# Stages that begin by sequence instead of after the whole stage before, with VectorE's first operations moved ahead

### What does this kernel compute?

```python
x = ln(x + rope_attention(x))       # stage 0
x = ln(x + top2_experts(x))         # stage 1
x = ln(x + latent_attention(x))     # stage 2
x = ln(x + channel_mix(x))          # stage 3: r * (relu(xk @ Wk)**2 @ Wv), xk and xr mix each row with the one before
x = ln(x + sigmoid_attention(x))    # stage 4: q, k, v = x * sign(.), sigmoid(4 * scores) under a causal mask
x = ln(x + top2_experts(x))         # stage 5
x = ln(x + linear_attention(x))     # stage 6: (q k^T) v with no softmax, computed as q (k^T v)
x = ln(x + mlp(x))                  # stage 7: relu(x @ W1 + b1) @ W2 + b2
```

### What was edited?

For the stages 3, 4, 6 and 7 the wait in enter on the stage before is left out on all engines. In its place each first use waits for what it needs: the X of its own sequence, and for shared banks and buffers the event of the stage before that frees them. Besides this, VectorE's first operations of stages 4, 6 and 7 are taken out of its loop for sequence 0 and issued from the tail of the stage before, ahead of that stage's last write of X. For stage 4 there are two parts: the clearing of V, lo and V of sequence 0 go ahead of the write of X of sequence 14, and the copy of Q goes ahead of that of sequence 15.

```diff
 def copy_in(c, e, act, s, par, rows):
+    act.wait_ge(rows.sem, rows.at(s))
...
 # SigmoidAttention.pe
+            pe.wait_ge(self.before.e["x"].sem, self.before.e["x"].at(s))
+            if s == 0:
+                pe.wait_ge(self.before.e["gated"].sem, self.before.e["gated"].at(B - 2))
...
             if n == 0:
                 pe.wait_ge(e["ks"].sem, e["ks"].at(s))
+                if s == 0:
+                    pe.wait_ge(self.before.e["gated"].sem, self.before.e["gated"].at(B - 1))
...
 # SigmoidAttention.act, weights
+            elif n == 0:
+                act.wait_ge(self.before.e["res"].sem, self.before.e["res"].at(B - 1))
...
 # SigmoidAttention: round_lo, values and q_copy become methods
+    def dve_first(self, dve, part):
+        c = self.c
+        if part == 0:
+            dve.memset(c.V[:, :, :, :, HD:HD + 1].rearrange("p a t h o -> p (a t h) o"), 0.0).then_inc(self.cleared, 1)
+            self.round_lo(dve, 0)
+            dve.wait_ge(self.cleared, 1)
+            self.values(dve, 0)
+        else:
+            self.q_copy(dve, 0)
...
 # ChannelMix.pe, front
+            if s == 0:
+                pe.wait_ge(self.before.e["res"].sem, self.before.e["res"].at(B - 1))
...
 # ChannelMix.dve
         def last_tail(s, par):
+            self.after.dve_first(dve, 0)
             norm_write(c, e, dve, s - 1)
             tail(s, par)
+            self.after.dve_first(dve, 1)
             norm_write(c, e, dve, s)
...
 # ChannelMix, LinearAttention and Mlp: GpSimd before xres, and VectorE before res
+            pool.wait_ge(self.before.e["x"].sem, self.before.e["x"].at(s))
...
-            if begun(s - 1):
-                dve.wait_ge(e["x"].sem, e["x"].at(s - 1))
+            last = self.before.e["x"] if s == 0 else e["x"]
+            dve.wait_ge(last.sem, last.at((s - 1) % B))
...
 # LinearAttention.pe, before the products into banks 2 and 3
+            elif s == 0:
+                pe.wait_ge(self.before.e["res"].sem, self.before.e["res"].at(B - 1))
...
 # LinearAttention.act, before xT
+            elif s == 0:
+                act.wait_ge(self.before.e["zlo"].sem, self.before.e["zlo"].at(B - 1))
+                act.wait_ge(self.before.e["acc"].sem, self.before.e["acc"].at(B - 1))
...
 # LinearAttention
+    def dve_first(self, dve):
+        self.rows_bias(dve, 0, 0)
...
             own_blocks(s, par)
             residual(s, par)
+            self.after.dve_first(dve)
             norm_write(c, e, dve, s)
...
 # Mlp.pe, front
+            if s < 2:
+                pe.wait_ge(self.before.e["res"].sem, self.before.e["res"].at(B - 2 + s))
...
 # Mlp.act, before xT
+            elif s == 0:
+                act.wait_ge(self.before.e["kv_ps"].sem, self.before.e["kv_ps"].at(B - 1))
...
 # Mlp
+    def dve_first(self, dve):
+        self.relu(dve, 0, 0)
...
 # Experts.dve
-        pipeline(dve, front, step, lambda s, par: norm_write(c, e, dve, s))
+        def last_tail(s, par):
+            self.after.dve_first(dve)
+            norm_write(c, e, dve, s)
+
+        pipeline(dve, front, step, last_tail)
...
 # enter
+        BY_SEQUENCE = (3, 4, 6, 7)
...
-                else:
+                elif n not in BY_SEQUENCE:
                     eng.wait_ge(phases[n - 1][1].e["x"].sem, phases[n - 1][1].e["x"].at(done))
```

More of the change, by code:

```diff
@@ L70, in pipeline, with copy_in @@
     tail(B - 1, (B - 1) % 2)
-def copy_in(c, e, act, s, par):
+def copy_in(c, e, act, s, par, rows):
+    act.wait_ge(rows.sem, rows.at(s))
     if begun(s - 2):
@@ L972, in act, with round_lo @@
                     weights(k, j)
+    def dve_first(self, dve, part):
[7 more added lines that the diff above has]
+            self.q_copy(dve, 0)
+    def round_lo(self, dve, s):
+        c, e, w = self.c, self.e, self.w
+        dve.wait_ge(e["hi"].sem, e["hi"].at(s))
+        if s > 0:
+            dve.wait_ge(e["kst_ps"].sem, e["kst_ps"].at(s - 1))
+        for j in range(2):
+            dve.scalar_tensor_tensor(c.lo[:, j], c.O[:, 1, 0:L], w["sqk"][:, j:j + 1], c.hi[:, j].bitcast(F32),
+                                     ALU.mult, ALU.subtract).then_inc(e["lo"].sem, 1)
@@ new lines, in values @@
+    def values(self, dve, s):
+        c, e, w = self.c, self.e, self.w
+        dve.wait_ge(self.before.e["x"].sem, self.before.e["x"].at(s))
+        if s >= 3:
+            dve.wait_ge(e["pv"].sem, e["pv"].at(s - 3))
+        dve.tensor_tensor(c.V[:, s % 3, :, :, 0:HD], c.X[:, s].rearrange("p t (h d) -> p t h d", d=HD),
+                          w["sv"][:].rearrange("p (h d) -> p h d", d=HD).unsqueeze(1).broadcast_to((P, T, NH, HD)),
+                          ALU.mult).then_inc(e["v"].sem, 1)
@@ L975, in dve, with q_copy @@
+    def q_copy(self, dve, s):
+        c, e = self.c, self.e
+        dve.wait_ge(e["qst_ps"].sem, e["qst_ps"].at(s))
+        if s >= 2:
+            dve.wait_ge(e["p2"].sem, e["p2"].at(s - 2))
+        dve.tensor_copy(c.QS[:, s % 2].rearrange("p g l -> p (g l)"),
+                        c.A[:].rearrange("p b n -> p (b n)")).then_inc(e["qs"].sem, 1)
     def dve(self, dve):
         c, e, w = self.c, self.e, self.w
[L978 to L998, removed]
@@ L1000, in residual @@
         def residual(s):
             dve.wait_ge(e["ctx_ps"].sem, e["ctx_ps"].at(s))
-            if s > 0:
-                dve.wait_ge(e["x"].sem, e["x"].at(s - 1))
+            last = self.before.e["x"] if s == 0 else e["x"]
+            dve.wait_ge(last.sem, last.at((s - 1) % B))
             dve.tensor_tensor(c.res[:], c.O[:, 1, L:2 * L].rearrange("p (t d) -> p t d", t=T), c.X[:, s], ALU.add)\
@@ L1006, in residual @@
             norm_stats(c, e, dve, s)
-        dve.memset(c.V[:, :, :, :, HD:HD + 1].rearrange("p a t h o -> p (a t h) o"), 0.0).then_inc(self.cleared, 1)
-        dve.wait_ge(self.cleared, 1)
         for k in range(self.first, self.last + 1):
             for j in range(6):
[L1012 to L1016, removed]
+                if j == 5 and 1 <= k + 2 < B:
+                    self.round_lo(dve, k + 2)
+                    self.values(dve, k + 2)
+                if j == 2 and 1 <= k + 1 < B:
+                    self.q_copy(dve, k + 1)
                 if j == 3 and self.live(k - 1):
@@ L1109, in first @@
         def first(s, par):
-            copy_in(c, e, act, s, par)
+            copy_in(c, e, act, s, par, self.before.e["x"])
             front(s, par)
@@ L1309, in step @@
             if has_front:
-                copy_in(c, e, act, k + 1, 1 - par)
+                copy_in(c, e, act, k + 1, 1 - par, self.before.e["x"])
             middle(k, par)
@@ L1317, in act, with rows_bias @@
         pipeline(act, first, step, tail)
+    def dve_first(self, dve):
+        self.rows_bias(dve, 0, 0)
+    def rows_bias(self, dve, s, par):
+        e, w = self.e, self.w
+        dve.wait_ge(e["kv_ps"].sem, e["kv_ps"].at(s))
+        if begun(s - 2):
+            dve.wait_ge(e["g_ps"].sem, e["g_ps"].at(s - 2))
+        for t in range(T):
+            dve.tensor_tensor(w["kv"][:, par, t], self.banks(par)[2 + t][:, 0:2 * P], w["bkv"][:], ALU.add)\
+               .then_inc(e["kv"].sem, 1)
     def dve(self, dve):
         c, e, w = self.c, self.e, self.w
[L1322 to L1328, removed]
         def own_blocks(s, par):
@@ L1356, in step @@
                 own_blocks(k - 1, 1 - par)
-            middle(k, par)
+            if k > 0:
+                self.rows_bias(dve, k, par)
             if has_tail and begun(k - 2):
@@ L1473, in act, with relu @@
         pipeline(act, first, step, lambda s, par: None)
+    def dve_first(self, dve):
+        self.relu(dve, 0, 0)
+    def relu(self, dve, s, par):
+        e, w = self.e, self.w
+        dve.wait_ge(e["h_ps"].sem, e["h_ps"].at(s, 2))
+        if begun(s - 2):
+            dve.wait_ge(e["y_ps"].sem, e["y_ps"].at(s - 2))
+        for j in range(2, 4):
+            dve.tensor_scalar(w["h"][:, par, j], self.banks(par)[3][:, (j - 2) * L:(j - 1) * L], w["b1"][:, j:j + 1],
+                              0.0, ALU.add, ALU.max).then_inc(e["hd"].sem, 1)
     def dve(self, dve):
         c, e, w = self.c, self.e, self.w
[L1478 to L1484, removed]
         def tail(s, par):
@@ L1500, in step @@
         def step(k, par, has_tail, has_front):
-            middle(k, par)
+            if k > 0:
+                self.relu(dve, k, par)
             if has_tail and begun(k - 2):
@@ L2592, in build @@
         N_MADE = 29
+        BY_SEQUENCE = (3, 4, 6, 7)
+        for n in range(3, 8):
+            phases[n][1].before = phases[n - 1][1]
+            phases[n - 1][1].after = phases[n][1]
         phases[0][1].rest = loaded["x"], 16 * len(loads["x"])
```

### Where does the old version spend its time?

How to read it: one execution, slowest core, us unless ns; L and a number is a source line. 1 busy time by engine, 2 the same in 40 slices (tenths; PEclk the granted TensorE clock), 3 DMA queues, 4 the chain that set the end, 5 groups by cost and what they waited for, 6 DMA issues and landing times.

```text
span 1524.9 us, 32393 instructions
## 1 busy us (share of the span) xinstructions
PE 1276.0 (84%) x11776; PEld 1020.7 (67%) x11776; DVE 947.9 (62%) x2545; ACT 745.7 (49%) x1338; POOL 606.4 (40%) x957
## 2 busy tenths in 40 slices
PE   4899999996179669999999864899959999998797
PEld 3666666665079546777776543666649999996586
DVE  3577777755348456887778377333326666656766
ACT  1355556542134234666665343688835455553332
POOL 0044444431734454765554433477730101102333
PEclk8699999975579767999999678799969999998989
DMA  7300000000122100010000000000000000000001
GB/s 267 95 2 2 2 2 2 2 2 1 46 66 80 39 21 11 9 60 2 2 2 2 1 1 1 1 2 2 2 1 1 2 1 2 1 2 1 1 21 36
DMA packets 32686, 30.25 MB, mean 20 GB/s; under 512 B 4673, under 2 KB 29329, under 8 KB 31889
## 3 DMA queue, kind: packets, MB, share of 16 engines
q1 hardware_dynamic: 30480, 23.98, 5.0%
q0 software_dynamic: 2048, 4.20, 1.0%
HBM read 17.95 MB, written 10.22 MB: 18 GB/s over the span
## 4 chain that ended last, share of the span: by engine, by line
PE 61%; DVE 12%; POOL 11%; issue 9%; ACT 4%; DMA 2%; SPq 0%; POOLq 0%; DVEq 0%; ACTq 0%
PE O L1662 8%; PE S L378 7%; PE A L332 4%; PE O L442 4%; PE O L2142 3%; POOL rstd L177 2%; PE S L1644 2%; POOL probs L813 2%; PE S L1646 2%; PE S L1645 2%; PE S L368 2%; PE A L354 2%; POOL X L820 2%; PE O L446 2%; PE A L355 2%
## 5 line engine op out<-in xcount | busy, mean ns | idle before, releaser
L237 POOL TENSOR_SCALAR_AFFINE_SELECT probs<-probs 128x512 f32<-128x512 f32 (+1 forms) x192 | 151.7, 790 | 363.3 <-ACT probs L583 363.3
L583 ACT ACTIVATE probs<-S 128x1024 f32<-128x1024 f32 x192 | 196.8, 1025 | 164.4 <-PE S L378 164.2
L695 DVE TENSOR_REDUCE nm<-S 128x4 f32<-128x1024 f32 x128 | 156.2, 1220 | 61.5 <-PE S L378 60.0
L1730 ACT ACTIVATE probs<-S,eb 128x256 f32<-128x256 f32 x256 | 107.6, 473 | 117.8 <-PE S L1646 117.8
L173 POOL TENSOR_TENSOR ve<-mv,eps 128x2 f32<-128x2 f32 x112 | 22.0, 197 | 354.9 <-DVE mv L165 354.9
L1662 PE MATMUL O<-ew,probs 128*128 128x128 f32 x1024 | 138.1, 278 | 0.3 <-ACT probs L1730 0.2
L1662 PEld LDWEIGHTS O<-ew,probs 128*128 128x128 f32 x1024 | 125.3, 192 | 5.2 <-ACT probs L1730 3.5
L378 PEld LDWEIGHTS S<-KS,QS 32*128 32x128 f32 x1024 | 75.8, 195 | 58.9 <-issue 58.9
L378 PE MATMUL S<-KS,QS 32*128 32x256 f32 (+1 forms) x1024 | 112.6, 320 | 0.0
L378 PE MATMUL S<-QM,KS 32*128 32x256 f32 (+1 forms) x1024 | 106.8, 309 | 2.0 <-DVE QM L718 1.2
L1877 DVE SCALAR_TENSOR_TENSOR probs<-O,sc,probs 128x128 f32<-128x128 f32 x224 | 68.3, 346 | 63.1 <-PE O L1662 58.3
(11 more groups left out here) (380 smaller groups left out, 3271.7 us busy)
## 6 DMA issues: line engine op xcount, KB each, us to landing
ew<-in_w SPq DMA_DIRECT2D x2, 2048.0 KB
moe_rows<-zeros SPq DMA_DIRECT2D x1, 2944.0 KB, 11.8
probs<-moe_rows SPq DMA_DIRECT2D x23, 128.0 KB, 2.6
ew<-in_w SPq DMA_DIRECT2D x2, 1024.0 KB
out<-X SPq DMA_DIRECT2D x16, 128.0 KB, 1.8
moe_made<-ctx_sb SPq DMA_DIRECT2D x12, 128.0 KB, 1.8
moe_made<-ctxT SPq DMA_DIRECT2D x11, 128.0 KB, 1.8
probs<-in_spread SPq DMA_DIRECT2D x1, 1024.0 KB, 5.1
```

Source lines behind the costliest of these rows:

```text
L237: pool.affine_select(block, block, [[0, heads], [1, P]], ALU.is_ge, 0.0, base=0, channel_multiplier=-1)\
L583: act.activation(c.probs[:, n].rearrange("p b g l -> p b (g l)"), c.S[:, 1], ACT.Exp, scale=self.scale)\
L695: dve.tensor_reduce(c.nm[:, 1, 2 * pr:2 * pr + 2, 2 * u:2 * u + 2], c.S[:, 0].rearrange("p b (g k) -> p b g k", g=2), AX.X, ALU.max, negat ...
L1730: act.activation(w["h"][:, x % 2, j], c.S[:, x % 2, bank, col:col + L], ACT.Relu, bias=w["b1"][:, x * self.NJ + j:x * self.NJ + j + 1]).th ...
```

### What were the times without the change?

| | us |
|---|---|
| median of 3 runs | 1522.17 (1520.83 to 1523.34) |
| the profiled execution's own time | 1526.61 |
| its span in the profile | 1524.9 |
| TensorE matmuls busy | 1276.0 (84%) |
| VectorE busy | 947.9 (62%) |
| ScalarE busy | 745.7 (49%) |
| GpSimd busy | 606.4 (40%) |

### Faster or slower?

Change in run time: -1.4%.

The changed kernel took 1502.61 us (median of 4 runs, 1491.50 to 1507.74) against 1522.62 us (4 runs, 1520.83 to 1523.34): a ratio of 0.9859, 95% interval 0.9823 to 0.9896. That is faster by about 20 us. A run more than 1.5% above the fastest of its kernel counts as slow and is left out of every ratio here. The profiled execution took 1507.74 us, with a span of 1505.9 us.

A forecast was written before the change was run, and what follows sets the result against it. No engine's throughput but the chain from last sequence to write of X bounds the seams. Starts of 16.7 us plus about 2.5 us of clock make 19 us; 1522.2 - 18.5 gives 1503.7 us, range 1499 to 1509.

The forecast's parts named there:

- Seam 1: Latent attention to channel mix: the new wait ends with the last residual, not the last X; gain about 3.7 us.
- Seam 2: Channel mix to sigmoid attention: transposes need only the last-but-one gated; q_copy starts near 949.9 instead of 955.58, about 5.7 us.
- the forecast pushback of the last-but-one normalisation: Channel mix to sigmoid attention: lo and V go first on VectorE and push back the last statistics by some 0.6 us.
- all later work shifts with the seam unchanged: All stages after a seam: later work was claimed to move earlier with the seams; no size of its own.
- Seam 3: Experts to linear attention: transposes start at 1375.5 instead of 1379.17, 3.7 us, plus 2 to 3 us of clock.
- the clock term: Experts to linear attention: with idle time under 1 us most of TensorE's slow stretch should go, 2 to 3 us.
- Seam 4: Linear attention to MLP: transposes start at 1447.3 instead of 1450.83, 3.6 us, plus 0.5 to 1 us of clock.
- Added waits "may cost a microsecond": In the stage loops: the added waits are nearly always met and may cost a microsecond.
- VectorE's first operations ahead of the last normalisation: At stage ends: they delay the last X by about 1 us, which only residual 0 wants, much later.
- The feared case: VectorE delays the last tail; TensorE does some 25 us of attention work at half speed; about 1528 us; slower 0.02.
- Its own two clock terms: TensorE's clock after the gaps: 2 to 3 us entering linear attention, 0.5 to 1 us entering MLP; summed as about 2.5 us.

### Why was the prediction right in sum, and where its terms were off?

The median came out at 1502.6 us where 1503.7 us had been forecast, 20.0 us less than before where 18.5 us had been forecast. The main cause is the one that was named: between two stages TensorE stood until the last sequence had been normalised, though the next stage's first sequence had its input long before. With waits by sequence TensorE's idle time ahead of the four restarts went from 21.0 us (4.25, 9.35, 3.76 and 3.59) to 3.7 us (0.61 and 3.06, and none at the last two). The other part is its clock, above all at the third seam. From the last residual's statistics of one stage to the first of the next, four seams together went from 72.2 to 51.1 us, 21 us less, and that difference came again to 0.1 us in a second trace of the changed kernel.

**Seam 1, 3.7 us from the removed wait for the last X: right.** Latent attention to channel mix gave 3.64 us: TensorE's idle time there went from 4.25 to 0.61 us.

**Seam 2, forecast 5.7 us, measured 5.2 us, from two errors that partly cancel.** This is channel mix to sigmoid attention. The forecast was that VectorE's copy of Q, the operation next needed, comes 5.7 us earlier. Against the start of the last statistics it moved from 7.11 us behind to 0.69 us behind, 6.4 us; the forecast pushback of the last-but-one normalisation by 0.6 us was 0.2 us. ScalarE's copy of K came 6.45 us nearer to those statistics, here in the trace before and, under it, in the changed one:

```profile
959.03 1.11 ACT L947 ACTIVATE KS<-A,one_rows 128x1024 fp32r<-128x1024 f32 x1 [6.22 <-PE A L856]
...
950.35 1.11 ACT L953 ACTIVATE KS<-A,one_rows 128x1024 fp32r<-128x1024 f32 x1 [6.77 <-PE A L860]
```

But 1.26 us of that was lost again before the residual of sequence 0. Most of this part runs at the half level (granted clock 0.50, 1.2 GHz instead of 2.4) in both kernels, and the clock did not rise as much earlier as the work moved: the K copy came 8.68 us earlier in the trace, and the end of the half level 5.9 us earlier (967.1 instead of 973.0 us). That the clock accounts for the whole 1.26 us is read from these figures; no run varied it alone. The step that failed is that all later work shifts with the seam unchanged.

**Seam 3, forecast 3.7 us plus 2 to 3 us of clock, measured 7.9 us.** This is experts to linear attention. The mechanism was right, the clock term too small: with 15 matmuls that nobody reads put into TensorE's idle time of the kernel before, and nothing else changed, the seam went from 14.42 to 10.57 us, 3.85 us for the clock by itself, and the change took it on to 6.52 us. Before, the half level lasted 10.2 us from 1379.1 us on. The forecast had worked from one group of four matmuls (1.91 us against 1.11 us) and set 2 to 3 us for the stretch; but TensorE's own work was the path for the first sequence and a half: in the chain that ended last, 9.4 of the 10.9 us from 1379.17 us on are TensorE's. The half level came here after 3.8 us of idle time. The Trainium skill, page TensorE: Matmul & The Clock Gate, Part 1, says that "the default state is throttled, and activity releases the throttle"; the seam filled with matmuls agrees, with a granted clock of 1.00 where it had been 0.50.

**Seam 4, forecast 3.6 us plus 0.5 to 1 us of clock, measured 4.3 us: right, in part by chance.** This is linear attention to MLP. Against the last statistics the transposes came 3.8 us earlier, and from them to the residual of sequence 0 it took 10.3 us instead of 10.8 us. TensorE's idle time of 3.59 us went, but the 3.48 us gap ahead of the last output did not, and the first eight MLP matmuls took 3.78 us before and after. The chance: in three other traces, of other kernels, in which this seam still waits for the whole stage it was 12.96 to 13.26 us, not 13.87 us, which leaves 3.4 to 3.7 us.

**Added waits "may cost a microsecond": about 2 us were given back, but not to the waits.** The channel mix took 56.94 us instead of 55.93 us. GpSimd's rstd, on which VectorE's next write of X waits in order, takes either 0.69 or 1.01 us; before, four of the twelve from 897 us to 939 us were of the short kind, in the changed trace one. Where it was short, the step from one sequence's residual to the next was 3.55 us instead of 3.79 us, and four such steps are the 1 us. In three other traces in which this stage still waits for the whole stage before, all twelve were long, and it took 56.90 to 56.92 us, as long as in the changed kernel, so this is not the change. The other large part, 0.8 us in the sigmoid attention, stays unexplained; kernels in which that stage is as before took from 142.0 to 145.1 us there. An rstd of the changed kernel beside a VectorE operation, one with VectorE idle, and under them one of the kernel before:

```profile
905.77 0.48 DVE L1175 SCALAR_TENSOR_TENSOR probs<-probs,nu 128x256 f32<-128x256 f32 x1
905.78 1.01 POOL L178 TENSOR_TENSOR rstd<-ve,minus_half 128x2 f32<-128x2 f32 x1
...
940.38 0.69 POOL L178 TENSOR_TENSOR rstd<-ve,minus_half 128x2 f32<-128x2 f32 x1
...
901.41 0.48 DVE L1151 SCALAR_TENSOR_TENSOR probs<-probs,nu 128x256 f32<-128x256 f32 x1
901.42 0.69 POOL L177 TENSOR_TENSOR rstd<-ve,minus_half 128x2 f32<-128x2 f32 x1
```

The first rstd starts together with a VectorE operation of two SBUF inputs and takes 1.01 us, the second finds VectorE idle and takes 0.69 us. The Trainium skill, page GPSIMD Engine Reference, section 8 (Key points), names contention on the SBUF interfaces with VectorE instructions that have two SBUF inputs. The first two agree, the third does not: all four short ones of the kernel before started 0.01 to 0.02 us after such an operation, as the long ones did. So what makes one short is open; no run here varies it by itself.

**VectorE's first operations ahead of the last normalisation: the delay was put too high, the gain not priced apart.** The bias of K and V at seam 3 held the last X until 1371.94 us, some 0.3 us later than its rstd where about 1 us had been forecast, and the trace shows nobody waiting for it. With VectorE's first operations put back behind the normalisation and the waits by sequence kept, seam 2 was 3.6 us longer and seam 3 1.3 us longer; seam 4 was not longer, as TensorE's first eight matmuls end after that X anyway (1438.2 against 1437.4 us). So the order is worth about 5 us and the waits about 16 us, and seam 2 without the order gives little (1.6 us), since what TensorE needs next comes from VectorE.

**The feared case did not come.** It was that TensorE would do some 25 us of its work in sigmoid attention at the half clock, which would give about 1528 us. The half level stood at that place in the kernel before too: it lasted from 945.6 to 973.0 us, 27.3 us, and in the changed kernel from 943.2 to 967.1 us, 23.9 us. From its first residual to its last the stage took 142.8 us instead of 142.0 us.

**The sum agrees partly by luck.** The forecast took 16.7 us of earlier starts, 2.5 us of clock and half a microsecond off for the waits. Its own two clock terms come to 2.5 to 4 us, of which the sum took the lowest; the clock measured 3.85 us at seam 3 and 0.5 us at seam 4. The stretches between and ahead of the seams, for which only the half microsecond for the waits had been set aside, took 2.1 us back, so 19 us were left in the pair of traces. And four runs of the changed kernel spread from 1491.5 to 1507.7 us, so a median within 1.1 us of the forecast is luck as well: in a second set of runs the changed kernel was 22.5 us faster than the kernel before (1499.64 against 1522.12 us).

Left open: why the first attention spends more time at the half level in some executions. One step of it took 28.2 us in some traces and 21.7 to 23.3 us in others, with and without the change. It is most of the 8 us between two traces of the changed kernel, and the kernel before spread over 25 us in that second set of runs, so a single median here is good to some microseconds only; the seams are good to 0.1 us when the clock is the same.

### What carries over to other kernels?

Price a seam between stages by its own timeline: idle time of the engine that restarts, plus what its clock loses in the first sequences, which can be as large again (here 3.85 us beside 4.05 us). Making waits finer on one engine can give little if the in-order neighbour that feeds it is not re-ordered too (1.6 of 5.2 us at seam 2); ask at each seam which operation of the next stage is needed first and what stands ahead of it. And when whole times spread by more than the effect, compare marks in the traces: the same operation of the same sequence, stage by stage.

### What was not expected of the hardware?

- Filling 3.5 us of idle time with unread matmuls shortened the kernel before by 3.85 us at seam 3, while 7.3 us of the same filling gave 0.65 us. A 128x128 f32 matmul on TensorE stood as two passes of 0.114 us in the trace.
- The half level lasted 10.2 us after 3.8 us of idle time at seam 3, though TensorE was busy for 3.36 and 3.84 us of two successive stretches of 4 us in it.
- The same work at the end of the first attention kept TensorE busy for 44.98 us in one execution of the changed kernel (granted clock 0.53) and for 35.41 us in another (0.66).
- GpSimd's power operation on 128x2 elements takes either 0.69 or 1.01 us in one and the same stage, and the short and the long ones can start equally close behind the same VectorE operation.
